# Gate and up weights in one transfer per 128 outputs, five buffers deep; early output rows and residual rows; last w_down pieces by row tile

## What was changed

- Gate and up weights of 128 outputs lie together in memory and come in one transfer (wgu), into one of five buffers; a buffer is loaded again once its own group is done. Before, a pair of transfers for 256 outputs went into one of two pairs of buffers.
- The output rows (ocT) of slots 0, 1 and 2 are each loaded once the part of xT under that slot has been read by the last weights' products; before, all three waited for the last product of all.
- In the last chunk the residual rows of all its tiles are loaded into buffers of their own (the gate and up buffers) when the last up product is done.
- In the second half of the last chunk the last three w_down pieces are multiplied tile by tile: tile 0 with all three, then tile 1, and so on; before only the last piece ended the tiles, in another order. VectorE takes the statistics of a tile right after its eviction and applies the norm of the tile before.
- ScalarE runs an Exp on one column before the last norms, and the counters of the statistics (s_zst) and of the applied norm (s_zln) are parted.

```diff
+NGU = 5
+TAIL = 3
...
+    def z_tail(self, c, eh):
+
+        return TAIL if c == self.nch - 1 and eh == 1 else 1
...
-        if eh == 1 and og == 31:
+        if eh == 1 and og == 31 and c < self.nch - 1:
...
+    def oc_free(self, c):
+
+        b = len(self.blocks) - 1
+        h = 0
+        while (h + 1 < len(self.blocks[b])
+               and self.chunk_tile[b][h + 1] < 4 * (self.oc_slot(c) + 1)):
+            h += 1
+        return self.ounits_done(self.nown - 1, NCT - 2) + h + 1
...
-        wgb = [at(f"wgb{i}", XT1 + 16384 * (1 + i), [128, 16 * 256], BF16)
-               for i in range(2)]
-        wub = [at(f"wub{i}", XT1 + 16384 * (1 + i) + 8192, [128, 16 * 256], BF16)
-               for i in range(2)]
+        wgu = [at(f"wgu{i}", XT1 + 16384 + 8192 * i if i < 4 else EVR + 12288,
+                  [128, 2 * 16 * 128], BF16) for i in range(NGU)]
+        yl = [at(f"yl{i}", XT1 + 16384 + 8192 * i, [128, D], F32) for i in range(4)]
...
+            for c in range(3):
+                e.wait_ge(s_qB, P.oc_free(c))
+                load_oc(c)
             e.wait_ge(s_qB, P.nou)
-            for c in range(3):
-                load_oc(c)
...
+                last = c == P.nch - 1
+                if last:
+                    e.wait_ge(s_u, 64 * P.nch)
+                    for tl in range(P.ntl[c]):
+                        tt = P.och_tile[c] + tl
+                        e.dma_start(out=yl[tl][:, :],
+                                    in_=y_st[tt * 128:(tt + 1) * 128, :]
+                                    ).then_inc(s_yl[tl], 16)
...
-                    e.wait_ge(s_wgu[om % 2], 32 * (om // 2 + 1))
+                    e.wait_ge(s_wgu[g % NGU], 16 * (g // NGU + 1))
...
+                    tail = P.z_tail(c, eh)
+                    for og in range(32 - tail):
...
+                            mm = down(eh, og, tl)
+                        mm.then_inc(s_z, 1)
+                    for tl in P.z_order(c, eh, 31):
+                        for og in range(32 - tail, 32):
+                            w = (c * 2 + eh) * 32 + og
+                            e.wait_ge(s_wd[w % NWD], 16 * (w // NWD + 1))
+                            mm = down(eh, og, tl)
+                        mm.then_inc(s_z, 1)
...
-            for tl in range(P.ntl[-1]):
+            e.activation(lsd[:, 0:1], sg_sb[:, 0:1], AF.Exp,
+                         scale=0.0).then_inc(s_pre, 1)
+            e.wait_ge(s_pre, 1)
+            for tl in P.z_order(P.nch - 1, 1, 31):
                 z_rstd(P.och_tile[P.nch - 1] + tl)
...
+                        if c == P.nch - 1 and eh == 1:
+                            z_stats(c, tl)
+                            if tl >= 1:
+                                z_apply(c, tl - 1)
...
-            for tl in range(P.ntl[-1]):
-                z_stats(P.nch - 1, tl)
-                z_apply(P.nch - 1, tl)
+            z_apply(P.nch - 1, P.ntl[-1] - 1)
...
-                for om in range(32):
-                    og = c * 32 + om
-                    if og < 2:
-                        e.wait_ge(s_at, 4 * P.och_tile[P.nch - 2 + og])
+                for go in range(64):
+                    g = c * 64 + go
+                    if g < 4:
+                        e.wait_ge(s_at, 4 * P.och_tile[P.nch - 2 + g // 2])
+                    elif g < NGU:
+                        e.wait_ge(s_at, 4 * P.otiles)
                     else:
-                        e.wait_ge(s_u, 2 * (og - 1))
-                    e.dma_start(out=wgb[og % 2][:, :], in_=wg_in[om]
-                                ).then_inc(s_wgu[og % 2], 16)
-                    e.dma_start(out=wub[og % 2][:, :], in_=wu_in[om]
-                                ).then_inc(s_wgu[og % 2], 16)
+                        e.wait_ge(s_u, g - NGU + 1)
+                    e.dma_start(out=wgu[g % NGU][:, :], in_=wgu_in[go]
+                                ).then_inc(s_wgu[g % NGU], 16)
```

More of the change, by code:

```diff
@@ L121, in z_rank, with z_done @@
         return self.z_order(c, eh, 31).index(tl)
+    def z_done(self, c, eh, tl):
+        return (self.z_base(c, eh) + 32 - self.z_tail(c, eh)
+                + self.z_rank(c, eh, tl) + 1)
+    def oc_free(self, c):
[5 more added lines that the diff above has]
+        return self.ounits_done(self.nown - 1, NCT - 2) + h + 1
     def z_base(self, c, eh):
@@ L141, in build_nc @@
     wout_in = din("woutT", [D, D], F32)
-    wg_in = din("wg_t", [32, 128, 16 * 256], I8)
-    wu_in = din("wu_t", [32, 128, 16 * 256], I8)
+    wgu_in = din("wgu_t", [64, 128, 2 * 16 * 128], I8)
     wd_in = din("wd_t", [2, 32, 128, 2 * 1024], I8)
@@ L195, in build_nc @@
         s_ynT = sems("s_ynT", 4)
-        s_wgu = sems("s_wgu", 2)
+        s_wgu = sems("s_wgu", NGU)
         s_wd = sems("s_wd", NWD)
@@ L203, in build_nc @@
         s_zev = sem("s_zev")
+        s_zst = sem("s_zst")
         s_zln = sem("s_zln")
@@ L206, in build_nc @@
         s_yr = sem("s_yr")
+        s_yl = sems("s_yl", 4)
+        s_pre = sem("s_pre")
         s_fin = sems("s_fin", 4)
@@ L433, in sync_program @@
                         ).then_inc(s_ynT[tl], 16)
+                last = c == P.nch - 1
[6 more added lines that the diff above has]
+                                    ).then_inc(s_yl[tl], 16)
                 for tl in range(P.ntl[c]):
                     tt = P.och_tile[c] + tl
[L436 to L441, removed]
+                    if not last:
+                        if tt >= 1:
+                            e.wait_ge(s_zln, 2 * tt)
+                        e.dma_start(out=yrb[:, :],
+                                    in_=y_st[tt * 128:(tt + 1) * 128, :]
+                                    ).then_inc(s_yr, 16)
+                    e.wait_ge(s_zln, 2 * (tt + 1))
                     e.dma_start(out=y_out[tt * 128:(tt + 1) * 128, :],
@@ L535, in tensor_program @@
                     g = c * 64 + go
-                    om = c * 32 + go // 2
-                    o0 = (go % 2) * 128
-                    e.wait_ge(s_wgu[om % 2], 32 * (om // 2 + 1))
+                    e.wait_ge(s_wgu[g % NGU], 16 * (g // NGU + 1))
                     if go < 2 and c > 0 and 2 + go < P.ntl[c - 1]:
@@ L545, in tensor_program @@
                         mm = e.matmul(ps_g[g % 2][:, 0:n],
-                                      wgb[om % 2][:, dc * 256 + o0:
-                                                  dc * 256 + o0 + 128],
+                                      wgu[g % NGU][:, dc * 128:(dc + 1) * 128],
                                       ynT[c % 2][:, dc * n:(dc + 1) * n],
@@ L552, in tensor_program @@
                         mm = e.matmul(ps_u[g % 2][:, 0:n],
-                                      wub[om % 2][:, dc * 256 + o0:
-                                                  dc * 256 + o0 + 128],
+                                      wgu[g % NGU][:, (16 + dc) * 128:
+                                                   (17 + dc) * 128],
                                       ynT[c % 2][:, dc * n:(dc + 1) * n],
@@ L557, in tensor_program, with down @@
                     mm.then_inc(s_u, 1)
+                def down(eh, og, tl):
+                    w = (c * 2 + eh) * 32 + og
+                    for oc2 in range(2):
+                        oc = og * 2 + oc2
+                        for q in range(2):
+                            mm = e.matmul(
+                                ps_z[tl][:, q * 512:(q + 1) * 512],
+                                fuse[:, oc * n + tl * 128:oc * n + (tl + 1) * 128],
+                                wdb[w % NWD][:, oc2 * 1024 + q * 512:
+                                             oc2 * 1024 + (q + 1) * 512],
+                                start=(oc == 0), stop=(oc == 63))
+                    return mm
                 for eh in range(2):
-                    for og in range(32):
+                    tail = P.z_tail(c, eh)
+                    for og in range(32 - tail):
                         w = (c * 2 + eh) * 32 + og
@@ L594, in rstd @@
                 n = count.get(s, 0)
+                if n:
+                    e.wait_ge(s, n)
                 e.activation(lsd[:, 0:1], mv[:, 1:2], AF.Ln,
@@ L674, in z_rstd @@
             def z_rstd(tt):
-                e.wait_ge(s_zln, 4 * tt + 2)
+                e.wait_ge(s_zst, 2 * tt + 2)
+                if tt >= 2:
+                    e.wait_ge(s_zln, 2 * (tt - 2) + 1)
                 rstd(lmv[tt % 2], lrs[tt % 2], s_zrs)
@@ L865, in z_stats @@
                 e.bn_stats(zst[tl][:, 18:24], zf[tl][:, 1536:2048]
-                           ).then_inc(s_zln, 1)
-                e.wait_ge(s_zln, 4 * tt + 1)
-                e.bn_aggr(lmv[tt % 2][:, :], zst[tl][:, :]).then_inc(s_zln, 1)
+                           ).then_inc(s_zst, 1)
+                e.wait_ge(s_zst, 2 * tt + 1)
+                e.bn_aggr(lmv[tt % 2][:, :], zst[tl][:, :]).then_inc(s_zst, 1)
             def z_apply(c, tl):
@@ L874, in z_apply @@
                           lrs[tt % 2]).then_inc(s_zln, 1)
```

(25 more changed lines are left out.)

## The program it belongs to

```python
def attn(x, W_qkv, W_out):            # x: (1, 16384, 2048), 16 heads of 128
    q, k, v = split(x @ W_qkv.T, 3)
    q = elu(q) + 1; k = elu(k) + 1
    kv_cumsum = cumsum(k * v, axis=2); k_cumsum = cumsum(k, axis=2)   # over the rows
    out = q * kv_cumsum / (q * k_cumsum + 1e-9)
    return out @ W_out.T * 128 ** -0.5

def ffn(x, w_gate, w_up, w_down, s_gate, s_up, s_down):   # int8 weights, 2048 -> 8192 -> 2048
    gate = silu((x @ w_gate) * s_gate)
    up = (x @ w_up) * s_up
    return ((gate * up) @ w_down) * s_down

y = x + layernorm(attn(layernorm(x), W_qkv, W_out))
y = y + layernorm(ffn(layernorm(y), w_gate, w_up, w_down, s_gate, s_up, s_down))
```

## Baseline

| what | core 3 | core 4 | core 7 (slowest) |
|---|---|---|---|
| span of the profiled execution, us | 5693.8 | 5698.3 | 5716.2 |
| mean granted TensorE clock | 0.990 | 0.987 | 0.989 |
| TensorE waits for the up weights (wub), us, times | 15.3, 7 | 39.3, 14 | 28.0, 10 |
| TensorE waits for the output rows (ocT), us | 8.1 | 8.7 | 9.5 |
| TensorE waits for xT at the start, us | 121.7 | 108.8 | 130.6 |

### One profiled run, no edit

How to read it: one execution, slowest core, us unless ns; L and a number is a source line. 1 busy time by engine, 2 the same in 40 slices (tenths; PEclk the granted TensorE clock), 3 DMA queues, 4 the chain that set the end, 5 groups by cost and what they waited for, 6 DMA issues and landing times.

```text
span 5716.2 us, 69777 instructions; the slowest of 8 cores (5484.7 to 5716.2 us)
## 1 busy us (share of the span) xinstructions
PE 5499.4 (96%) x27712; PEld 2714.6 (47%) x27712; DVE 1713.7 (30%) x3235; ACT 926.0 (16%) x1775; POOL 405.6 (7%) x772
## 2 busy tenths in 40 slices
PE   1899999999999999999999999999999999999997
PEld 0444444444444444444555544444455545645553
DVE  4333333333333333332566663110021011101101
ACT  0111111111111111111333311110011001101100
POOL 0000000000000000000000000001100110111011
PEclk8999999999999999999999999999999999999998
DMA  8534444433444344453344264435455665556555
GB/s 191 124 93 92 93 96 102 98 92 92 92 97 102 86 98 106 87 106 67 65 86 79 50 218 171 157 147 166 162 219 216 212 220 218 207 188 225 220 193 184
DMA packets 394641, 788.40 MB, mean 138 GB/s; under 512 B 265136, under 2 KB 272816, under 8 KB 341040
## 3 DMA queue, kind: packets, MB, share of 16 engines
q0 software_dynamic: 110592, 536.92, 32.1%
q1 hardware_dynamic: 283696, 246.70, 15.6%
HBM read 616.73 MB, written 36.80 MB: 114 GB/s over the span
## 4 chain that ended last, share of the span: by engine, by line
PE 93%; DMA 4%; DVE 1%; issue 1%; SPq 1%; ACT 0%; POOL 0%; DVEq 0%; ACTq 0%; POOLq 0%
PE psA L464 23%; PE psA L472 23%; PE psz L578 12%; PE ps_gu L545 12%; PE ps_gu L552 12%; PE psB L495 9%; PE psO L524 3%; DMA wub<-wu_t 2%; DMA xb<-x_all 1%; SPq L341 0%; DVE lst L698 0%; DMA yrb<-y_st 0%; DVE xnb L703 0%; DMA ocT<-oT_st 0%; DMA sdb<-sd_b 0%
## 5 line engine op out<-in xcount | busy, mean ns | idle before, releaser
L464 PE MATMUL psA<-xT,wt 128*128 128x512 bf16 (+1 forms) x6144 | 1370.4, 376 | 130.6 <-DMA xT<-xnb 130.6
L472 PE MATMUL psA<-xT,wt 128*128 128x512 bf16 (+1 forms) x6144 | 1361.4, 375 | 0.0
L464 PEld LDWEIGHTS psA<-xT,wt 128*128 128x128 bf16 x6144 | 602.8, 98 | 835.8 <-issue 144.1
L472 PEld LDWEIGHTS psA<-xT,wt 128*128 128x128 bf16 x6144 | 601.2, 98 | 697.6
L545 PE MATMUL ps_gu<-ynT,wgb 128*128 128x384 bf16 (+1 forms) x4096 | 770.6, 342 | 40.8 <-DMA wub<-wu_t 28.0
L552 PE MATMUL ps_gu<-ynT,wub 128*128 128x384 bf16 (+1 forms) x4096 | 762.1, 339 | 0.0
L578 PE MATMUL psz<-wdb,fuse 128*128 128x512 bf16 x3328 | 720.1, 379 | 1.7 <-DMA wdb<-wd_t 1.1
L730 DVE SCALAR_TENSOR_TENSOR phb<-psA,r2b 128x512 f32<-128x512 f32 (+1 forms) x384 | 261.4, 681 | 1191.7 <-ACT r2b L616 1191.7
L545 PEld LDWEIGHTS ps_gu<-ynT,wgb 128*128 128x128 bf16 x4096 | 402.6, 98 | 368.8 <-issue 54.6
L613 ACT ACTIVATE r2b<-psA 128x512 f32<-128x512 f32 (+1 forms) x384 | 226.2, 589 | 2044.6 <-PE psA L464 2044.6
L552 PEld LDWEIGHTS ps_gu<-ynT,wub 128*128 128x128 bf16 x4096 | 400.8, 98 | 319.7 <-issue 0.2
(11 more groups left out here) (55 smaller groups left out, 1599.9 us busy)
## 6 DMA issues: line engine op xcount, KB each, us to landing
wgb<-wg_t POOLq DMA_DIRECT2D x128, 1024.0 KB, 5.3
wub<-wu_t POOLq DMA_DIRECT2D x128, 1024.0 KB, 7.3
wdb<-wd_t POOLq DMA_DIRECT2D x256, 512.0 KB, 3.5
wt<-wqkv_t POOLq DMA_DIRECT2D x240, 512.0 KB, 7.2
xb<-x_all SPq DMA_DIRECT2D x107, 1024.0 KB, 5.9
xrb<-x_all SPq DMA_DIRECT2D x13, 1024.0 KB, 6.6
y_st<-yb SPq DMA_DIRECT2D x13, 1024.0 KB, 3.9
yrb<-y_st SPq DMA_DIRECT2D x13, 1024.0 KB, 7.3
```

Of the source, the lines that this page charges most:

```text
L464: mm = e.matmul(psA[2 * (m % 4)][:, 0:n], wt[w % NRING][:, dc * 128:(dc + 1) * 128], xT[P.buf[b]][:, x0 + dc * n:x0 + (dc + 1) * n], start ...
L472: mm = e.matmul(psA[2 * (m % 4) + 1][:, 0:n], wt[(w + 1) % NRING][:, dc * 128:(dc + 1) * 128], xT[P.buf[b]][:, x0 + dc * n:x0 + (dc + 1) * n],
```

## Forecast, written ahead of the run

TensorE, busy 96% of core 7's span, was taken as the bound; 28 + 6 + 11.5 + 14 = 59.5 us brings core 7 to 5657 us. Allowing 4 us against the 5710 median, it predicted 5655 us, range 5638 to 5680.

## Timing with the edit

New time over old: 0.9916, so faster.

The changed kernel takes 0.9916 of the time before (95% interval 0.9887 to 0.9945): 5661.94 and 5662.82 us, against 5703.51 to 5716.67 us. The profiled execution took 5662.82 us, its span is 5661.0 us on core 7; core 3 spans 5654.1 us and core 4 5628.7 us.

A forecast was written before the change was run, and what follows sets the result against it.

The forecast's parts named there:

- Each buffer pair was asked for only one pair ahead; five buffers give 21 us to land: Gate and up weights, core 7: with four groups, about 21 us, for a transfer to land, all 28.0 us of up-weight waits go.
- 6 us of slow clock: Gate matmuls behind the up-weight waits, core 7: 8.5 us dearer than up matmuls, about 2 us of it staying; 6 us won.
- The output rows come early, 9.5 us and 2 us of slow clock: Output-row loads, core 7: rows loaded before they are needed, saving a 9.5 us wait and 2 us of slow clock behind it.
- a gain of 43 us: Core 3's whole span: would win about 43 us from 5693.8, to 5651 us.
- level, as forecast: Slowest cores after the change: core 7 at 5657 us and core 3 at 5651 us called level, core 4 lower.
- The end is 14 us shorter, VectorE being the limit: After core 7's last matmul: residual rows early, VectorE alone limits at 6.6 us a tile; 14 us less, store unchanged.
- 15 us against 30: Tail of core 7: end about 15 us after the last matmul, against 30 us from first eviction to last addition's end.
- The sum: Core 7's whole span: 28 + 6 + 11.5 + 14 = 59.5 us won, bringing it to 5657 us.
- The 4 us allowed for weight waits that stay: Whole kernel: 4 us allowed, against the median of 5710 us, for waits that stay.
- The way to the slower side: Eight cores' deeper fetching delays transfers and w_down pieces; 2 us waits at some 30 places give 5715 us; slower 0.02.

## Looking back

### Why the prediction was right, and where its steps were wrong

**The main cause.** The kernel is faster because TensorE no longer waits for gate and up weights. With only the weight transfers changed, core 7, the slowest, went from 5716.1 to 5679.0 us (means of 31 and 4 executions), and its waits from 28.0 us to none. All changes together bring it to 5657.6 us. The waits came where the transfer of a weight pair and that of rows fell together, and either change ended them: with the stores of finished rows and the loads of residual rows cut to 16 of 2048 columns, the kernel before had no such wait on core 7 and spanned 5680.6 us. The rest of the gain is the shorter end, 13.4 us in the two traces, and the early output rows, 9.5 us.

**"Each buffer pair was asked for only one pair ahead; five buffers give 21 us to land": right sum, wrong reason.** This is how the prediction explained the waits for the up weights. It took all 28.0 us and 6 us of slow clock away, and both went (gate matmuls 770.6 to 764.0 us, up matmuls unchanged). But depth isn't what did it. With three buffers of one group each instead of five, which gives the same 10.4 us from asking to need as the old pairs had, core 7 had 1.1 us of waits and a mean span of 5659.2 us against 5657.6 us with five. The step that failed is the one from "late" to "not deep enough". Before, 2 MB of weights were asked for in one burst just behind 2 MB of rows, and TensorE wanted them 11.1 us after the rows' store was issued, where 4.2 MB at the measured 361 GB/s take 11.6 us by estimate, and 14.7 us passed until it had them. With one transfer per 128 outputs the burst holds 1 MB of weights, and the next is asked for 5.2 us later. More buffers for the old pairs were not tried, so it stays open whether depth alone would have ended the waits; it wasn't needed. Cores 0 and 5, whose groups of 512 columns leave 15.9 us from the store to the need, never waited for a pair.

**"The output rows come early, 9.5 us and 2 us of slow clock": right for core 7, wrong for the cores next to it.** On core 7 the wait fell from 9.5 us to none; alone the early rows were worth 8.7 us. The prediction gave core 3 a gain of 43 us, a sum that only comes out with some 10 us for its output rows. Core 3 still waits 8.0 us (8.1 before), core 4 10.5 us (8.7 before). The output rows go into three slots that lie over xT, and the number of a core's chunks sets which slot the first chunk gets. On core 7, with four chunks, it is slot 0, free after 61 of the 64 last products. On core 3 with three chunks and core 4 with six it is slot 1, and the part of xT under it is read until the last product (48 of 48 and 96 of 96), so the load starts no sooner than before. The mean of core 3's spans fell from 5687.6 to 5656.2 us, by 31. As core 7 was the slowest, the miss cost little: the two came out level, as forecast.

**"The end is 14 us shorter, VectorE being the limit": right.** From the last matmul to the end of the span it is 19.3 instead of 32.7 us, 13.4 us less, and VectorE has no gap over 0.2 us in between. The prediction set 15 us against 30, but its 30 us start at the first eviction; from the last matmul's end to the end of the last addition it was 28.4 us before and is 15.0 us now. With the old order and only the residual rows early it was 24.7 us, so 8.0 us come from the early rows and 5.4 us from the order.

**The sum.** 59.5 us were forecast for core 7 from its profiled span, and 55.2 us came. The 4 us allowed for weight waits that stay weren't needed; instead the waits for xT at the start, which no edit touches, were 4.3 us longer, and those for w_down 2.2 us. The forecast of 5655 us is 7 to 8 us below the two times measured, 5661.94 and 5662.82 us, mostly for its start: it counted from a median of 5710 us, and the mean of core 7's 31 spans before is 5716.1 us.

**What the prediction didn't see: the parts overlap.** Alone, the weights bring 37.1 us, the new end 26.8 us and the output rows 8.7 us, 72.6 in all, where the whole change brings 58.5 us. The new end alone also cut the pair waits from 28.0 to 15.5 us, so both parts claim the same waits; hence putting the pairs back into the changed kernel cost only about 19 us. About 3 us of that is the residual load that no longer falls into the last chunk. The rest isn't explained: the early output rows alone leave the waits at 27.4 us, and the counters of the new end alone leave them at 24.3 us and the time at 1.0004 (0.9993 to 1.0015) of before.

**The way to the slower side** was eight cores fetching more deeply and delaying each other. It didn't happen: w_down waits rose by 2.2 us on core 7, and no core waits for gate or up weights.

### What to carry to other kernels

A weight wait that returns at a fixed interval can point at another transfer with that period: look at what is asked for in the 10 us before it, and add up the bytes against the rate that the DMA engines reach there. Ask for weights in the piece that the next group needs; here three buffers filled that way did as well as five. Weigh a part both alone and by taking it out of the whole, since here the two answers were 37 and 19 us; and read a slot or buffer rule for every core's plan, not for the slowest only.

### What the runs showed of the hardware that was not expected

- The pair waits of core 7 lie between 0.4 and 4.3 us, but many are near 2.9 us in the kernel before and near 1.4 us in the one with only the new end, with the same transfers asked for at the same distances (2.90 us at 4250.81 us, 1.45 us at 4244.79 us). In both, the DMA engines moved 361 GB/s in the 11.2 us from the store's issue on. Waits near 1.4 us stand in the trace of before too, on core 1 (1.39 us at 3429.74 us).
- The median landing of a weight transfer differs by 0.6 us (7.3 and 6.7 us) between the kernel before and the one that differs from it only in its counters, with no effect on the time (ratio 1.0004).
- A wait of 3.67 us was followed by 4 us at a mean granted clock of 0.57, and the group behind it took 4.44 us; the wait of 2.90 us one row tile later was followed by a group of 2.76 us. The length of the wait alone doesn't tell: behind a shorter one, of 2.69 us, the group from 4715.83 us on took 4.44 us at a mean granted clock of 0.61.
